# Graph layers on one core: node counts kept for pairs of tiles in one PSUM bank in place of groups of four in two

### What is the reference?

```python
def _L0_gnn_ref(node_states, edge_index, edge_type_ids, W_self, b_self, W_msg, b_msg, rel_emb):
    msg = (node_states[src] + rel_emb[rel_ids]) @ W_msg.T + b_msg
    agg = segment_sum(msg, dst) / maximum(deg, 1.0)[:, None]
    return node_states @ W_self.T + b_self + agg

def sage_conv(x, src, dst, W_l, W_r, b, num_nodes):
    agg = segment_mean(x[src], dst, num_nodes)
    return agg @ W_l.T + b + x @ W_r.T

x = _layernorm(x + _L0_gnn_ref(x, edge_index, edge_type_64, ...), axis=-1)
h = swish(sage_conv(x, src, dst, W1_l, W1_r, b1, n))
x = _layernorm(x + sage_conv(h, src, dst, W2_l, W2_r, b2, n), axis=-1)
```

### What was edited?

A window now belongs to two tiles (a set), spans 19 nodes and lies in one bank; four windows are in flight. A tile's count product writes all 25 blocks, 275 columns, at once. The hand-over to the next window is made for each pair of tiles, with one product over the 25 blocks and one for the relation rows. ScalarE still copies a window in two halves of 13 and 12 blocks, now 19 columns each, and loads its eight base registers in every fourth group. The bases, `next_node` and `next_block` are made for 208 sets in place of 104 groups, `next_hot` is twice as large, and the separate `iota_type` constant and its four GpSimd instructions are gone. The checks of the edge list on VectorE late in the kernel are rewritten for sets.

```diff
+SETS = TILES // PAIR
-RING = 2
+RING = 4
-GROUP_W = 38
-MOST_SHIFT = GROUP_W - TILE_W
+SET_W = 19
+MOST_SHIFT = SET_W - TILE_W
-TYPE_W = 19
-TYPE_COL = (0, 5, 12, 19)
...
-        next_hot = sb("next_hot", [P, 2, BLOCKS, NEXT], F16)
-        window_hot = sb("window_hot", [P, 2, NEXT * PAIRS, TYPE_W, PAIR], F16)
+        next_hot = sb("next_hot", [P, 2, BLOCKS, NEXT * PAIRS], F16)
+        window_hot = sb("window_hot", [P, 2, NEXT * PAIRS, SET_W, PAIR], F16)
...
-        def window(group, half):
-            count = HALVES[half].stop - HALVES[half].start
-            return ps[:, 2 * (group % RING) + half, 0:count * GROUP_W].rearrange(
-                "p (b w) -> p b w", w=GROUP_W)
+        def window(tiles):
+            return ps[:, tiles % RING, 0:BLOCKS * SET_W].rearrange(
+                "p (b w) -> p b w", w=SET_W)
...
-                if group % 8 == 0:
+                if group % 4 == 0:
                     bases = nc.values_load_multi_w_load_instructions(
-                        base_i[0:1, group:group + 8],
+                        base_i[0:1, group * PAIRS:group * PAIRS + 8],
...
-                for half in range(2):
-                    act.wait_ge(counted[half], group + 1)
-
-                    if group:
-                        act.wait_ge(copied[half], group)
-                    nc.scalar.copy(A[:, HALVES[half], bass.ds(bases[group % 8], GROUP_W)],
-                                   window(group, half)).then_inc(copied[half], 1)
+                for tiles in range(group * PAIRS, (group + 1) * PAIRS):
+                    act.wait_ge(counted, tiles + 1)
+
+                    for half in range(2):
+
+                        if tiles:
+                            act.wait_ge(copied[half], tiles)
+                        nc.scalar.copy(
+                            A[:, HALVES[half], bass.ds(bases[tiles % 8], SET_W)],
+                            window(tiles)[:, HALVES[half]]).then_inc(copied[half], 1)
...
-                def blocks(half, t):
+                def blocks(t):
+                    tile = GROUP * group + t
+                    at = bass.ds(places[t], TILE_W) if t % PAIR else slice(0, TILE_W)
                     return nc.tensor.matmul(
-                        window(group, half)[:, :, at[t]], row(tiles[t], LOW_AT, P),
-                        blocks_of(tiles[t], half), start=group == half == t == 0,
-                        stop=t == GROUP - 1, skip_group_check=True)
+                        window(tile // PAIR)[:, :, at], row(tile, LOW_AT, P),
+                        row(tile, M_AT, TILE_C).rearrange("p (b w) -> p b w", w=TILE_W),
+                        start=tile == 0, stop=t % PAIR == 1, skip_group_check=True)
...
+                def share(tiles):
+
+                    then, tile = tiles + 1, PAIR * tiles + 1
+                    if then >= RING:
+                        wait_sets_copied(pe, then - RING + 1)
+                    nc.tensor.matmul(
+                        window(then)[:, :, 0:1], row(tile, LOW_AT, P),
+                        next_hot[:, group // NEXT % 2, :, tiles % (NEXT * PAIRS)].unsqueeze(2),
+                        start=True, stop=False, skip_group_check=True)
+                    return nc.tensor.matmul(
+                        relations(then)[:, 0:1], row(tile, TYPE_AT, P),
+                        next_node[:, tiles:tiles + 1], start=False, stop=False,
+                        skip_group_check=True)
...
                 pe.wait_ge(v_hot, group + 1)
-                for t in range(GROUP):
-                    last = blocks(0, t)
-                    if t + 1 < GROUP:
-                        types(t)
-                last.then_inc(counted[0], 1)
-                blocks(1, 0)
-                blocks(1, 1)
-                types(GROUP - 1)
-                blocks(1, 2)
-                if not ends:
-                    share(0)
-                blocks(1, 3).then_inc(counted[1], 1)
-                if not ends:
-                    share(1)
-                    nc.tensor.matmul(relations(then)[:, 0:1], row(tiles[-1], TYPE_AT, P),
-                                     next_node[:, group:group + 1], start=False, stop=False,
-                                     skip_group_check=True).then_inc(released, 1)
+                for t in (0, PAIR):
+                    tiles = (GROUP * group + t) // PAIR
+                    blocks(t)
+                    types(t)
+                    types(t + 1)
+                    blocks(t + 1).then_inc(counted, 1)
+                    if tiles + 1 < SETS:
+                        last = share(tiles)
+                if group + 1 < GROUPS:
+                    last.then_inc(released, 1)
```

More of the change, by code:

```diff
@@ L29 @@
 SLOTS = 3
-RING = 2
+RING = 4
 BLOCKS = (N + P - 1) // P
 TILE_W = 11
-GROUP_W = 38
-MOST_SHIFT = GROUP_W - TILE_W
+SET_W = 19
+MOST_SHIFT = SET_W - TILE_W
 HALVES = (slice(0, 13), slice(13, BLOCKS))
 TILE_C = BLOCKS * TILE_W
-TYPE_W = 19
-TYPE_COL = (0, 5, 12, 19)
-REL_C = (BLOCKS - 1 - HALVES[1].start) * GROUP_W
-LAST_BASE = N - 13
-WIDTH = LAST_BASE + GROUP_W
+REL_C = (BLOCKS - 1) * SET_W
+LAST_BASE = N - 4
+WIDTH = LAST_BASE + SET_W
 CHUNK = 512
@@ L130 @@
 NO_NODE = 4096
-assert TYPE_COL[-1] + TYPE_W <= GROUP_W and GROUPS % (2 * NEXT) == 0
-assert WIDTH % 2 == 0 and 13 * GROUP_W <= 512 and LAST <= P and CHUNKS == 7
+assert GROUPS % (2 * NEXT) == 0 and SETS % 8 == 0
+assert WIDTH % 2 == 0 and BLOCKS * SET_W <= 512 and LAST <= P and CHUNKS == 7
 assert N - (BLOCKS - 1) * P <= REL_ROW and EARLY * SUB + SUB > EARLY_TILES
@@ L283, in by_tile, with by_set @@
             return buffer.rearrange("p (g t) -> p g t", t=GROUP)
+        def by_set(buffer):
+            return buffer.rearrange("p (s t) -> p s t", t=PAIR)
         def sum_T(q):
@@ L341, in dense_bank, with relations @@
             return (6, 2)[slot_of(q)]
-        def window(group, half):
-            count = HALVES[half].stop - HALVES[half].start
-            return ps[:, 2 * (group % RING) + half, 0:count * GROUP_W].rearrange(
-                "p (b w) -> p b w", w=GROUP_W)
-        def relations(group):
-            return ps[:, 2 * (group % RING) + 1, REL_C:REL_C + GROUP_W]
+        def window(tiles):
+            return ps[:, tiles % RING, 0:BLOCKS * SET_W].rearrange(
+                "p (b w) -> p b w", w=SET_W)
+        def relations(tiles):
+            return ps[:, tiles % RING, REL_C:REL_C + SET_W]
         def projected(c):
@@ L386, in gnn_program @@
         v_hot = sem("v_hot")
-        counted = [sem(f"counted{k}") for k in range(2)]
+        counted = sem("counted")
         released = sem("released")
@@ L419, in gnn_program, with wait_sets_copied @@
         table_checked = sem("table_checked")
+        def wait_sets_copied(eng, sets):
+            for half in range(2):
+                eng.wait_ge(copied[half], sets)
         def wait_copied(eng, groups):
-            for half in range(2):
-                eng.wait_ge(copied[half], groups)
+            wait_sets_copied(eng, PAIRS * groups)
         free_words = whole.bitcast(F32)
@@ L1017, in types @@
                 def types(t):
-                    column = slice(TYPE_COL[t], TYPE_COL[t] + TYPE_W)
+                    tile = GROUP * group + t
                     return nc.tensor.matmul(
-                        relations(group)[:, column], row(tiles[t], TYPE_AT, P),
-                        window_hot[:, group // NEXT % 2, tiles[t] // PAIR % (NEXT * PAIRS), :,
-                                   t % PAIR], start=group == t == 0, stop=False,
-                        skip_group_check=True)
@@ L1025, in share @@
[L1025 to L1032, removed]
-                pe.wait_ge(v_hot, group + 1)
-                for t in range(GROUP):
-                    last = blocks(0, t)
-                    if t + 1 < GROUP:
-                        types(t)
@@ new lines, in types @@
+                        window_hot[:, group // NEXT % 2, tile // PAIR % (NEXT * PAIRS), :,
+                                   t % PAIR], start=False, stop=False, skip_group_check=True)
+                def share(tiles):
[9 more added lines that the diff above has]
+                        next_node[:, tiles:tiles + 1], start=False, stop=False,
+                        skip_group_check=True)
@@ L1214, in _ @@
                 mine = group % LOADED * GROUP
-                count(group, places[mine + 1:mine + GROUP])
+                count(group, places[mine:mine + GROUP])
                 for c in range(1, CHUNKS):
@@ L1254, in _ @@
         def _(dve):
-            nc.vector.memset(next_node[:, GROUPS - 1:GROUPS], 0.0)
-            nc.vector.memset(next_block[:, GROUPS - 1:GROUPS], 0.0)
+            nc.vector.memset(next_node[:, SETS - 1:SETS], 0.0)
+            nc.vector.memset(next_block[:, SETS - 1:SETS], 0.0)
             for slot in range(SLOTS):
                 nc.vector.memset(hot_slots[slot][:, :, TYPE_AT:TYPE_AT + REL_ROW, :], 0.0)
-            for bank in range(2 * RING):
+            for bank in range(RING):
```

(101 more changed lines are left out.)

47 lines of the change are left out of this document (18 added, 29 removed).

### What did one profiled run look like?

One profiled execution on the slowest core, in us unless ns is written; L12 is line 12 of the kernel. 1 busy time (PEld: TensorE's weight loads), 2 busy tenths in 40 slices (PEclk: granted clock), 3 DMA queues, 4 the chain that ended last, 5 costly groups with the idle time before them and its releaser, 6 DMA issues.

```text
span 327.0 us, 10318 instructions
## 1 busy us (share of the span) xinstructions
PE 317.4 (97%) x3878; PEld 245.6 (75%) x3878; DVE 232.1 (71%) x632; ACT 167.1 (51%) x370; POOL 5.0 (2%) x20
## 2 busy tenths in 40 slices
PE   5999999999999999999999999999999999999994
PEld 3999999999999999999974554554564545545663
DVE  7999989999999999999686964404408246145154
ACT  2888767789788798797722331321322311211212
POOL 6000000000000000000000000000000000000000
PEclk9999999999999999999999999999999999999999
DMA  6300000000000000000021111111011112220111
GB/s 217 114 4 2 2 4 10 2 5 10 4 2 9 3 6 8 5 5 6 5 59 24 28 26 24 27 24 29 12 22 24 26 28 58 52 56 28 33 45 37
DMA packets 22087, 8.88 MB, mean 27 GB/s; under 512 B 16671, under 2 KB 21652, under 8 KB 22036
## 3 DMA queue, kind: packets, MB, share of 16 engines
q1 hardware_dynamic: 21748, 8.10, 10.1%
q10 hardware_dynamic: 288, 0.07, 0.1%
HBM read 3.02 MB, written 1.60 MB: 14 GB/s over the span
## 4 chain that ended last, share of the span: by engine, by line
PE 93%; ACT 3%; issue 1%; DVE 1%; POOL 1%; ACTq 0%; DVEq 0%; POOLq 0%
PE ps L1114 40%; PE ps L1092 20%; PE ps L1012 19%; PE ps L1187 4%; PE ps L1168 4%; PE ps L1064 2%; ACT counts L952 2%; PE ps L1144 2%; PE ps L1019 1%; PE ps L1029 1%; POOL iota L815 1%; PE ps L1199 1%; ACT scaled L895 1%; PE ps L1049 0%; DVE stats L1519 0%
## 5 line engine op out<-in xcount | busy, mean ns | idle before, releaser
L1114 PE MATMUL ps<-counts,table 128*128 128x512 f16 (+3 forms) x785 | 134.0, 329 | 0.0
L952 ACT CAST counts<-ps 128x494 f32 x208 | 107.0, 576 | 26.3 <-PE ps L1012 25.0
L1114 PEld LDWEIGHTS ps<-counts,table 128*128 128x128 f16 x785 | 63.9, 97 | 65.1 <-issue 0.4
L1092 PE MATMUL ps<-table,counts 128*128 128x128 f16 x1200 | 81.9, 219 | 0.0
L1092 PEld LDWEIGHTS ps<-table,counts 128*128 128x128 f16 x1200 | 67.8, 97 | 0.0
L1012 PE MATMUL ps<-hot 128*128 128x143 f16 (+1 forms) x560 | 59.9, 232 | 0.4 <-issue 0.4
L1408 DVE TENSOR_TENSOR hot<-iota,edges 128x1100 f16<-128x1100 f16 x70 | 50.6, 723 | 0.0
L1012 PEld LDWEIGHTS ps<-hot 128*128 128x128 f16 x560 | 48.1, 101 | 1.0 <-DVE hot L1408 0.5
L1401 DVE TENSOR_TENSOR hot<-iota,edge_rows 128x768 f16<-128x768 f16 x70 | 38.5, 550 | 1.9 <-PE ps L1049 1.5
L1019 PE MATMUL ps<-window_hot,hot 128*128 128x19 f16 x280 | 38.8, 178 | 0.0
L895 ACT ACTIVATE scaled<-ps,rdeg 128x128 f32<-128x128 f32 (+1 forms) x74 | 21.4, 372 | 22.0 <-PE ps L1168 22.0
(11 more groups left out here) (146 smaller groups left out, 318.9 us busy)
## 6 DMA issues: line engine op xcount, KB each, us to landing
edge_rows<-table SPq DMA_TRANSPOSE x54, 2.3
table<-x_turned SPq DMA_DIRECT2D x1, 832.0 KB, 8.0
out<-new_first SPq DMA_DIRECT2D x3, 256.0 KB, 2.6
table<-x_turned SPq DMA_DIRECT2D x1, 512.0 KB, 6.5
out<-hot SPq DMA_DIRECT2D x2, 256.0 KB
window_hot<-table SPq DMA_TRANSPOSE x23, 2.3
iota<-table SPq DMA_TRANSPOSE x21, 2.3
counts<-counts SPq DMA_DIRECT2D x6, 53.0 KB
```

The lines of the kernel that those rows point to most:

```text
L952: nc.scalar.copy(A[:, HALVES[half], bass.ds(bases[group % 8], GROUP_W)], window(group, half)).then_inc(copied[half], 1)
L1092: last = nc.tensor.matmul(ps[:, sums_bank(q), at:at + P], A[:, b, tile * P:(tile + 1) * P], table0[:, b, which, :], start=k == at == 0, st ...
L1114: last = nc.tensor.matmul(ps[:, sums_bank(q), 0:nodes], table[:, b, which, :], A[:, b, at:at + nodes], start=b == which == 0, stop=b + 1 = ...
```

### What were the times without the change?

| what | value |
|---|---|
| time, median of 3 runs | 329.02 us (328.7 to 329.13) |
| span of the profiled execution | 327.0 us |
| busy: PE, PE weight loads, DVE, ACT | 317.4, 245.6, 232.1, 167.1 us |
| evictions of windows (ACT, line 952), whole run | 208, mean 576 ns; ACT idle just before them 26.3 us |
| idle of ACT before them from 20 to 160 us, put down to TensorE's count | 24.4 us in 57 waits, longest 0.8 us |
| other ACT work, 20 to 160 us | normalising 16 x 501 ns, scaling 20 x 386 ns, 4 x 641 ns, 4 x 581 ns, 4 x 302 ns |
| `next_hot`, 100 elements (DVE, line 1388) | 254 ns, once in four groups |
| `window_hot`, 304 elements (DVE, line 1393) | 308 ns, once in four groups |
| granted TensorE clock | 1.00 in every stretch that was read |

### Faster or slower?

New time over old: 1.0137, so slower.

The changed kernel takes 333.69 us (333.21 to 333.81) against 328.86 us for the kernel before: a ratio of 1.0137, 95% interval 1.0118 to 1.0156, so 4.8 us slower. The span of the profiled execution went from 327.0 to 332.0 us.

What follows compares the result with a forecast made beforehand. The prediction took ScalarE to become the limit of the count stage, with TensorE waiting for banks at the hand-over. Sum: 329 - 2 (TensorE) + 2 (VectorE) + 10 (ScalarE) = 339 us, range 329 to 352 in 8 of 10 cases.

Steps and rivals of the forecast that it cites:

- ScalarE's 10 us: Count stage: ScalarE becomes the limit, TensorE waits for banks at the hand-over; 10 us in the sum, from 5 to 15.
- TensorE's term: Count stage: fifteen products become twelve over the same columns, saving at most about 0.02 us a group, 2 us in all.
- ScalarE's term: Count stage: 416 shorter evictions replace 208, 25 to 40 us more ScalarE work, stage ending 5 to 15 us later.
- VectorE's term: Count stage: doubled next_hot costs 0.1 us in every fourth group, up to 2.7 us where VectorE limits; 2 in the sum.
- The other way: Count stage: short evictions overlap fully, three saved TensorE products worth 0.04 us a group, about 325 us; faster given 0.16.

### Why the direction was right and the reason wrong

The prediction was that the kernel gets slower, by 10 us, because ScalarE becomes the limit and TensorE waits for it at the hand-over products. It got slower, by 4.8 us, and ScalarE was not the limit. Two steps failed: ScalarE's 10 us, of which the traces show nothing on the path, and TensorE's term, a gain of 2 us, in which the hand-over products had no price. That the time still moved the way that was forecast is luck: the loss came from the engine for which a gain was forecast.

**The main cause** is on TensorE: the hand-over of a shared node to the next window. In the changed layout the columns of one hand-over lie 16 bytes apart, where they lay 8 bytes apart, and the hand-over is made twice in a group of four tiles in place of once. A 25-column product at 16 bytes holds TensorE 48 ns; the hand-over of a group went from 89 to 160 ns. With the columns laid next to each other, and nothing else changed, the kernel took 331.12 us in place of 333.69; with 8 bytes between them, 330.79 us. So 2.6 to 2.9 of the 4.8 us are the 16-byte gap (2.5 to 3.2 us, if each kernel is taken against the kernel before on its own chip). With the 25-column product issued twice and nothing else added, the kernel took 341.76 us, so what TensorE does there is on the path. The Trainium skill, page "Advanced Engine Details and Errata", section "SBUF Cachelines", says that SBUF has lines of 16 bytes and that at least two accesses to a line are needed to absorb the memory's latency. The runs agree: two columns to a line (8 bytes apart) cost as little as neighbours, 192 against 190 ns, and one to a line (16 bytes) cost 212 ns and held up the product behind it. Gaps between 8 and 16 bytes were not run.

**TensorE's term** was a gain of up to 0.02 us a group from fewer products, 2 us in all. Its half on the other products held: 520 ns for the four merged count products against 516 ns for eight, 114 against 124 ns for the four products of the relation rows, and splitting the count products again cost 1.5 us. What failed is that the hand-over products were counted ("three to four") and not priced. Their width went from 13 and 12 columns to 25 twice, and their gap from 8 to 16 bytes; both stood in the diff, in the shape of `next_hot`. In place of -2 us the sum of a group grew by 65 ns between undisturbed starts. The stage paid 3.2 us, less than 104 x 65 ns = 6.8 us. In the first 24 groups VectorE paced both kernels, as these stretches show, kernel before and then kernel after (busy time of TensorE, its weight loads, VectorE, ScalarE, GpSimd; clock and DMA):

```profile
20.00:40.00 20.00, 19.83 (x335) 19.47 (x335) 19.97 (x47) 15.79 (x32) 0.00 (x0) 1.00 0.01 3
```

```profile
20.00:40.00 20.00, 19.73 (x283) 17.84 (x282) 19.97 (x47) 16.98 (x55) 0.00 (x0) 1.00 0.01 2
```

And the kernel before had small waits ahead of the hand-over, 68 ns in the mean over a median of 61, that shrank to 132 over 130. By means over 40 to 150 us a group grew by about 0.04 us (1.455 to 1.499 us), and 80 groups at that are about the 3.2 us.

**ScalarE's term** was 25 to 40 us more work and an end of the stage 5 to 15 us later, 10 in the sum. The stage grew by 3.2 us in all, and none of it is seen to wait for ScalarE. ScalarE's busy time grew by 13.9 us over the run (167.1 to 181.0), and TensorE's products have no listed wait for it between 20 and 160 us, while ScalarE waited 14.8 us for them. The forecast took most of an eviction's time not to shrink with its width; its own two rows, 591 ns for 494 columns and 563 ns for 456, say 0.74 ns a column, which is 364 of the 591 ns, and 247 columns then measured 377 ns. The spacing was forecast at 0.29 to 0.33 us and came out at 0.27 to 0.29 us. The larger error was the base: two evictions of the kernel before were put at 0.92 us, twice their distance in a burst, while most pairs came with idle time behind them and kept ScalarE busy for 1.04 us. Four now mostly come in bursts, each overlapping the next, and take about 4 x 0.28 = 1.1 us; over the whole run the evictions' busy time went from 107.0 to 121.9 us, 1.03 to 1.17 us a group. The extra loads of base registers, put at 3 to 5 us, show as 1.3 us of listed idle time put down to issue ahead of evictions (10 to 180 us), against 0.2 us before.

**VectorE's term**, 2 us for the doubled `next_hot`, was right in its work: 254 ns became 362 ns, 26 times, 2.8 us. Little of it stood on the path: counted from the landing of the list of destination nodes, VectorE reached group 24 only 0.16 us later than before.

**The other way**, three saved products worth 0.04 us a group, fell too: with each count product split in two again, four more products a group, the kernel took 335.24 us, 1.5 us or 0.014 us a group more.

What is left of the 4.8 us after the 16-byte gap is about 2 us. In the run with neighbouring columns 0.9 us of it lies in the count stage, where the hand-over still costs 114 ns a group against 89 and TensorE now has small waits for ScalarE ahead of it (138 ns in the mean over a median of 130). 1.5 us of its trace lie behind the stage, 1.1 us in the changed kernel's, where the prediction expected no change. No run isolated them; the last section has what the traces show.

### What carries over to other kernels?

Fewer products are no gain by themselves on an engine whose starts already lie as far apart as the columns take (here 516 ns for eight count products and 520 ns for four); price every product that a regrouping adds, by its columns and by the gap between them in memory. When a buffer that TensorE reads by column gets twice as many entries to a row, the gap doubles with it: put the index that the product runs over innermost, or keep the gap at the 8 bytes that cost next to nothing here (192 against 190 ns). A product slow to stream can show in the row of the innocent one behind it (here 163 to 185 ns), so compare distances between starts, not only mean durations.

### What did the runs show of the hardware?

What a product of few columns costs can show one start later: 25 columns 2 or 8 bytes apart let the next product start after 32 ns and the one behind that after 25 ns, while 16 bytes apart the second distance grew to 47 ns. The Trainium skill, page "TensorE: Matmul & The Clock Gate", section "Wait — 56ns, not 53.3ns?", says that starts never come closer than about 25 ns and that back to back, at the clock of 2.4 GHz, a product takes its columns at that rate and about 2.5 ns more. The traces agree for the shortest products (25 ns) and for 128 columns (56 ns). An estimate by it for the 275-column count product is 117 ns; 130 ns were measured at a granted clock of 1.00, the 2.4 GHz level. What the 13 ns are was not tested.

The end of the kernel differs by about a microsecond between kernels with the same work there. The last rows of the timeline, kernel after, and then kernel before:

```profile
327.99 0.35 DVE L1550 TENSOR_SCALAR hot<-hot,moments,small 128x128 f32<-128x128 f32 x1
328.36 0.86 SPq L809 DMA_DIRECT2D out<-hot  x1
```

```profile
324.18 0.35 DVE L1548 TENSOR_SCALAR hot<-hot,moments,small 128x128 f32<-128x128 f32 x1
324.56 0.36 SPq L806 DMA_DIRECT2D out<-hot  x1
```

From the issue of the last store to the end of the span it is 332.04 - 328.36 = 3.7 us, against 327.04 - 324.56 = 2.5 us. In the traces of the seven kernels the packets of that last store took 1.0 to 1.1 us where no packet of the two queues that the profile calls instruction queues fell among them, 1.5 to 1.6 us where two of one queue did, and 2.0 to 2.3 us where packets of both did. In the seven traces those packets fall at different places. That they are the cause is argued from these traces alone; no run moved them by themselves.
